# First attention of a fused two-block kernel: two heads on the upper and lower half of TensorE's rows, with the planner's costs changed to match

## The chip, the cores and the metric

One Trainium2 chip, all 8 cores. Each core computes one of the eight sequences (512 tokens, 128 features) with the same program and the same weights; no core talks to another. The metric is the device time of the slowest core in microseconds (us); lower is better. The kernel before took 216.13 us (median of 3 runs, 213.44 to 216.83).

## The reference, cut to what matters

The change sits in the first attention: 16 heads of width 8, a softmax over 512 keys, values shared by all heads.

```python
xn = _ln(x, g1, b1)
q = _lin(xn, Wq, bq).reshape(b, n, H, HD) / np.sqrt(HD)      # H = 16, HD = 8
k = _lin(xn, Wk, bk).reshape(b, n, H, HD)
score = jax.nn.softmax(jnp.einsum('bihd,bjhd->bhij', q, k), axis=-1)
v = _lin(xn, Wv, bv).reshape(b, n, R, HD)                    # R = 8
out = jnp.einsum('bhij,bjrd->bihrd', score, v)
...                                   # softmax over R, output projection, a small MLP
```

Behind it stand two layers of local attention (8 heads of 64, window 64), each with its own MLP, and two layernorms around the whole.

## The kernel before, in words

**Splitting q and k.** Scores are computed from bf16 parts: each projection is split into three bf16 pieces, and a head's 8 numbers become 48 rows (`ROWS`) of products of pieces. Two further rows (`MAX_ROWS`) carry the row maximum, so one head takes 50 rows. Two heads make a **slot**; there are 8 slots. Head 0 of a slot lives in rows 0 to 63 and head 1 in rows 64 to 127 of `k_stack`. There are two copies of q: `q_stack0` holds head 0 in rows 0 to 63 and zeros below, `q_stack1` the reverse. A matmul of either with the whole `k_stack` uses all 128 rows, and the zeros drop the other head. Both copies, and `k_stack`, are filled with zeros first (L1166 on VectorE, L1397 and L1406 on GpSimd). Slots 0 to 3 are laid out by matmuls with a 0/1 matrix (`spread`) and copied from PSUM by `lay_k`, `lay_q` and `lay_q_end` (L1006, L1013, L1240; one copy for each half of q). Slots 4 to 7 go through a scratch in DRAM (`spill`, `stack`).

**The steps of the search.** For each of 4 query tiles `k` and 8 slots `s`:

- `max s k` (TensorE, L834): 2 matmuls of 512 columns, one for each head, into the two banks of a pair of PSUM banks.
- `rowmax s k` (VectorE, L1247): reduces both banks, and frees the pair.
- `gsplit g k` (GpSimd), `gturn g k` (TensorE) and two `gcopy g k r` (ScalarE, L1018), for a group `g` of two slots: the negated maximum is split, turned and written into two rows of q.
- `st s k` (TensorE, L847): 8 matmuls of 128 columns, the scores transposed, into a pair of banks; here the maximum is already subtracted.
- `probs s k` (ScalarE, L1026): one exponential over both banks, 1024 elements a partition.
- `pv s k` (TensorE, L857): 16 matmuls on the left or right 64 columns of the array; then `raw s k` (ScalarE, L1031) copies the result.

When a tile's 8 slots are done, its "end" steps follow (`rden` to `ln3_norm`), then tile by tile the local layers (`h_turn`, `qk`, ... `mlp2`, `x_next`).

**What sets the order.** A list scheduler (`Plan.order`) writes one order for each engine from costs in nanoseconds given in `plan_search` and `plan_local`. Of the steps that are ready it takes the one with the earliest start; where starts are equal, as when several steps wait for the same PSUM pair, it takes the lowest rank. Ranks are the planned position plus tables of numbers by step (`TAKEN` and its relatives; `max` has -0.06 there and `pv` 3.455). PSUM has four pairs of banks; `max` and `st` take a whole pair. Each engine then works strictly in its order. `TILING` names how a step uses the array (all of it, columns, rows), and the planner adds `RETILE = 20` ns where it changes.

Of the kernel before, what the change touches and what calls it, by code (L numbers as in the profile page):

```python
# [45 lines left out]
MAX_ROW, MAX_ROWS = 0, 2  # L46
BLOCK = P // 2


# [108 lines left out]
def taken(name):  # L158
# [3 lines left out]
    if stage:  # L162
# [5 lines left out]
        if tile % 2:  # L168
# [4 lines left out]

TILING = {"pv": "columns", "o": "columns", "h_turn": "whole", "gturn": "whole", "max": "whole", "st": "whole",
          "s": "whole", "proj": "whole", "x_turn": "whole", "att_turn": "whole", "n2_turn": "whole", "qkT": "whole",
# [197 lines left out]
def laid(s):  # L373

    return [(lay_of(s), s, 0), ("lay_q_end", s, 1), ("lay_k", s)]

# [10 lines left out]
def plan_search(p, at):  # L387
# [38 lines left out]
    for s in range(SPREAD):  # L426
        for a in (1, 0):
            step(-0.45 + 0.05 * s if s < 2 else -0.1)
            add(("spread", s, a), "PE", 660, [("low", a), ("load_spread", s // 2)], "one",
                ("lay_k", s) if a else [(lay_of(s), s, 0), ("lay_q_end", s, 1)])  # L430
            if a:
                add(("lay_k", s), "ACT", 690, [("spread", s, a)])
            else:
                add((lay_of(s), s, 0), "DVE" if s < 2 else "ACT", 690, [("spread", s, a)])
                add(("lay_q_end", s, 1), "ACT", 690, [("spread", s, a), ("fill_q",)])
    for g in range(SPREAD // 2, QUADS):
        step(-0.45 + 0.2 * g)
        for a in (1, 0):
            add(("stack", a, g), "SP", 950,
                [("spill", 0), ("spill", 1), ("stack", 0, g - 1) if a and g > SPREAD // 2 else None, ("fill_q",)], land=3000)  # L440

# [5 lines left out]
    for k in range(T):  # L447
        for g in range(QUADS):
            slots = (2 * g, 2 * g + 1)
            step(0.25 * k + 0.06 * g)  # L450
            for s in slots:
                add(("max", s, k), "PE", 427, ([("stack", a, g) for a in range(2)] if s >= SPREAD else laid(s))
                    + [("rowmax", s, k - 1) if k else None, step_before("gsplit", g, k, STEP_BUFFERS)], "two", ("rowmax", s, k))
                add(("rowmax", s, k), "DVE", 1220, [("max", s, k)])
# [7 lines left out]
            for s in slots:  # L462
                add(("st", s, k), "PE", 435, [("gcopy", g, k, r) for r in range(2)]
                    + [slot_before("pv", s, k, PROBS_BUFFERS)], "two", ("probs", s, k))
# [158 lines left out]
def build(nc, t, out):  # L623
    ctx = ExitStack()
    with ctx:
# [34 lines left out]

        s_fills, s_heat, s_zero = semaphore("fills"), semaphore("heat"), semaphore("zero")
        pairs = [ctx.enter_context(nc.psum_tensor(f"pair{i}", [P, 2, S], F32))[:, :, :] for i in range(BANKS // 2)]
# [106 lines left out]
        fills = [(neg_half[:, :], -0.5), (wv[:, RV:RAWC], 0.0), (bias_v[:, RV:RAWC], 1.0), (ks[:, :, :].bitcast(F32), 0.0)]  # L769
        late_fills = {"fill_q": [(qs[1][:, :, :].bitcast(F32), 0.0)],  # L770
                      "clear": [(gb[:, :, :, :].bitcast(F32), 0.0), (ahead[:, 0:1], 0.0), (ahead[:, P + 1:], 0.0)],
                      "wipe": [(q_t[:, :, :, :, :], 0.0), (h_t[64:P, 0:1], 0.0), (v_mix[:, :, :, :], 0.0)]}
# [3 lines left out]
        with nc.Block() as block:  # L776

            @block.tensor
            def _(pe):
# [14 lines left out]
                for name in orders["PE"]:  # L794
# [32 lines left out]
                    elif kind == "max":  # L827
# [5 lines left out]
                        for r in range(2):  # L833
                            m = mm(z[:, r, :], qs[r][:, s, j * P:(j + 1) * P], ks[:, s, :])  # L834
                    elif kind == "gturn":
# [5 lines left out]
                    elif kind == "st":  # L841
# [133 lines left out]
            def _(act):  # L975
# [3 lines left out]
                for name in orders["ACT"]:  # L979
# [22 lines left out]
                    elif kind == "lay_k":  # L1002
                        s, = ix
                        act.wait_ge(*upto("spread", s, 1))
                        act.wait_ge(s_fills, len(fills))
                        m = A(ks[:, s, :], bank("spread", s, 1), ACT.Identity, bias=cols[:, ONES_COL:ONES_COL + 1])  # L1006
                    elif kind == "lay_q_end":
                        s, r = ix
                        act.wait_ge(*upto("spread", s, 0))
                        act.wait_ge(s_zero, 1)  # L1010
                        act.wait_ge(*upto("fill_q"))
                        rr = slice(BLOCK * r, BLOCK * r + BLOCK)
                        m = A(qs[r][rr, s, :], bank("spread", s, 0)[rr, :], ACT.Copy)  # L1013
                    elif kind == "gcopy":
                        g, k, r = ix
                        act.wait_ge(*upto("gturn", g, k))
                        rr = slice(BLOCK * r + MAX_ROW, BLOCK * r + MAX_ROW + MAX_ROWS)
                        m = A(qs[r][rr, 2 * g:2 * g + 2, k * P:(k + 1) * P],  # L1018
                              bank("gturn", g, k)[rr, 0:2 * P].rearrange("p (u n) -> p u n", u=2), ACT.Copy)
# [110 lines left out]
            def _(dve):  # L1130
# [34 lines left out]

                dve.memset(qs[0][:, :, :].bitcast(F32), 0.0).then_inc(s_zero, 1)  # L1166
                for name in orders["DVE"]:
# [67 lines left out]
                    elif kind == "lay_q":  # L1235
                        s, r = ix
                        dve.wait_ge(*upto("spread", s, 0))
                        dve.wait_ge(s_zero, 1)
                        rr = slice(BLOCK * r, BLOCK * r + BLOCK)
                        m = dve.tensor_copy(qs[r][rr, s, :], bank("spread", s, 0)[rr, :])  # L1240
                    elif kind == "rowmax":
# [305 lines left out]
            def _(sp):  # L1547
                for name in orders["SP"]:
# [5 lines left out]
                    elif kind == "load_search":  # L1554
                        sp.wait_ge(s_fills, len(fills))
                        for dst, src in search_loads:
# [20 lines left out]
                    elif kind == "stack":  # L1577
                        a, g = ix
                        sp.wait_ge(*upto("spill", a))
                        sp.wait_ge(s_fills, len(fills))  # L1580
                        sp.wait_ge(s_zero, 1)
                        sp.wait_ge(*upto("fill_q"))
                        for r in range(2):
                            h = heads_of(2 * g)[r]
                            here = slice(BLOCK * r + row_of(0), BLOCK * r + row_of(0) + ROWS)
                            sp.dma_start(stack((ks if a else qs[r])[here, 2 * g:2 * g + 2, :]),
                                         scratch[a, :, :, h:h + 2, :].rearrange("c d h n -> (c d) (h n)")).then_inc(s, 16)
# [90 lines left out]
```

## Time and profile before

| | |
|---|---|
| median of 3 runs | 216.13 us (213.44, 216.13, 216.83) |
| span of the profiled execution, slowest core | 212.0 us (8 cores: 208.1 to 212.0) |
| TensorE matmul | busy 193.8 us, 91% |
| VectorE | busy 164.4 us, 78% |
| ScalarE | busy 151.7 us, 72% |
| GpSimd | busy 108.9 us, 51% |
| search (first `max` to last `pv`) | about 21 to 111.5 us |

The span is from the first to the last instruction of a core; the rest of a run's time lies around it, and runs differ. The profiled execution's own time is not listed apart from its span, so the span of 212.0 us is set beside the median of 216.13 us: 4.1 us lie between them. A busy TensorE means that matmuls are in flight; their ends are modelled, so distances between starts say more than durations.

### The profile page before, as it was taken

How to read it: one execution, taken by the hardware profiler on the slowest of the kernel's cores; microseconds unless marked ns; L12 is line 12 of the kernel's file. 1: busy time of each engine (PE TensorE's matmuls, PEld its weight loads, DVE VectorE, ACT ScalarE, POOL GpSimd, SP SyncE). 2: the span in 40 equal slices, each digit the busy share in tenths (PEclk: the TensorE clock that was granted, in tenths of full speed). 3: DMA queues.
4: the chain of work that ended last, by engine and by line, in shares of the span. 5: the costliest groups of instructions: out<-in, count | busy, mean ns of one | idle time of the engine just before them, and what ended most of it. 6: DMA issues, size and time to landing. Idle time of an engine off the chain costs nothing. (4 is left out here: it accounts for less than half of the span.)

```text
span 212.0 us, 6332 instructions; the slowest of 8 cores (208.1 to 212.0 us)
## 1 busy us (share of the span) xinstructions
PE 193.8 (91%) x2325; PEld 146.9 (69%) x2325; DVE 164.4 (78%) x357; ACT 151.7 (72%) x404; POOL 108.9 (51%) x189
## 2 busy tenths in 40 slices
PE   7497999869999999998999998999999999998991
PEld 2262557648676889688688676668669866877991
DVE  4857999772998774492786888899988799986494
ACT  2145677826777778768796978698878989698840
POOL 4639750100371355296784678753687039733362
PEclk9669999979999999999999999999999999999999
DMA  4987845874000000020000022000120001201001
GB/s 108 136 227 168 169 116 112 246 235 165 9 3 3 3 3 3 0 53 3 2 3 5 4 48 49 1 3 0 26 53 2 2 16 36 51 5 25 3 9 43
DMA packets 9050, 11.37 MB, mean 54 GB/s; under 512 B 1550, under 2 KB 6200, under 8 KB 9020
## 3 DMA queue, kind: packets, MB, share of 16 engines
q1 hardware_dynamic: 8588, 10.75, 21.1%
q8 instruction: 20, 0.33, 0.7%
q10 hardware_dynamic: 432, 0.21, 0.4%
q14 instruction: 10, 0.08, 0.1%
HBM read 7.29 MB, written 1.84 MB: 43 GB/s over the span
## 5 line engine op out<-in xcount | busy, mean ns | idle before, releaser
L1247 DVE TENSOR_REDUCE gm<-pair 128x2 f32<-128x1024 f32 x32 | 37.5, 1214 | 4.7 <-PE pair L781 4.4
L781 PE MATMUL pair<-vt,probs 128*64 128x65 f32 x1024 | 36.8, 226 | 2.4 <-issue 2.4
L781 PEld LDWEIGHTS pair<-vt,probs 128*64 128x64 f32 x1024 | 32.7, 139 | 8.7 <-issue 5.1
L977 ACT ACTIVATE probs<-pair 128x1024 f32<-128x1024 f32 x32 | 32.5, 1025 | 6.0 <-PE pair L781 5.9
L1386 POOL TENSOR_TENSOR rn<-rn,neg_half 128x8 f32<-128x8 f32 x16 | 27.9, 1746 | 1.3
L977 ACT ACTIVATE wexp<-pair,wm 128x128 f32<-128x128 f32 x64 | 22.7, 377 | 4.1 <-DVE wm L1317 3.9
L781 PE MATMUL pair<-wqkv,h_t 128*128 128x512 f32 x48 | 24.0, 609 | 0.4 <-ACT h_t L977 0.2
L1132 DVE TENSOR_TENSOR work<-pair,rot 128x512 f32<-128x512 f32 x32 | 21.2, 680 | 0.0
L781 PE MATMUL pair<-q_stack,k_stack 128*128 128x128 bf16 x256 | 19.3, 222 | 0.3 <-issue 0.2
L781 PE MATMUL pair<-k_stack,q_stack 128*128 128x512 bf16 x64 | 18.1, 396 | 0.6 <-ACT k_stack L977 0.4
L1467 POOL CAST gb<-gm 128x4 bf16<-128x4 f32 x16 | 3.3, 207 | 29.7 <-DVE gm L1247 29.6
L781 PEld LDWEIGHTS pair<-q_stack,k_stack 128*128 128x128 bf16 x256 | 15.3, 98 | 3.5 <-issue 1.5
L977 ACT ACTIVATE q_stack<-pair 2x256 bf16<-2x256 f32 (+1 forms) x38 | 15.2, 405 | 3.4 <-PE pair L781 2.9
L781 PEld LDWEIGHTS pair<-k_t,q_t 128*128 128x128 f32 x128 | 16.8, 192 | 0.6
L781 PE MATMUL pair<-k_t,q_t 128*128 128x128 f32 (+1 forms) x128 | 16.8, 274 | 0.0
L977 ACT ACTIVATE raw<-pair 128x130 f32<-128x130 f32 x32 | 9.0, 284 | 9.3 <-PE pair L781 9.0
L1514 POOL TENSOR_SCALAR rn<-ss 128x8 f32<-128x8 f32 x16 | 4.8, 301 | 20.8 <-DVE ss L1291 20.6
L977 ACT ACTIVATION_READ_ACCUMULATOR wexp<-pair,wm 128x1 f32 x64 | 13.9, 217 | 0.0
L781 PE MATMUL pair<-rest_k,w 128*114 128x128 f32 (+1 forms) x96 | 13.6, 278 | 0.0
L1132 DVE TENSOR_TENSOR work<-work 128x512 f32<-128x512 f32 (+3 forms) x21 | 12.8, 608 | 0.2
L1132 DVE TENSOR_TENSOR wexp<-wexp,wsum 128x512 f32<-128x512 f32 x16 | 12.4, 772 | 0.5
L977 ACT ACTIVATE work<-pair 128x512 f32<-128x512 f32 x16 | 9.7, 604 | 3.7 <-PE pair L781 3.5
(165 smaller groups left out, 427.1 us busy)
## 6 DMA issues: line engine op xcount, KB each, us to landing
v_mix<-v_nat SPq DMA_DIRECT2D x14, 128.0 KB, 2.3
wqkv<-in_wqkv SPq DMA_DIRECT2D x2, 768.0 KB, 9.0
spread<-in_spread SPq DMA_DIRECT2D x2, 384.0 KB, 9.0
parts_scratch<-shared SPq DMA_DIRECT2D x2, 384.0 KB, 5.1
w<-in_w SPq DMA_DIRECT2D x2, 341.0 KB, 8.5
parts_scratch<-shared SPq DMA_DIRECT2D x2, 256.0 KB, 5.3
work<-in_tables SPq DMA_DIRECT2D x1, 512.0 KB, 5.2
wo<-in_wo SPq DMA_DIRECT2D x2, 256.0 KB, 7.2
```

Source lines behind the costliest of these rows:

```text
L781: return pe.matmul(b_out, lhsT, rhs, start=start, stop=stop, skip_group_check=True)
L977: return act.activation(dst, src, fn, **kw)
L1132: return dve.tensor_tensor(dst, a, b, op)
L1247: m = dve.tensor_reduce(gm[:, i % STEP_BUFFERS, s % 2, :], bank("max", s, k), AX, ALU.max, negate=True)
L1386: return pool.tensor_tensor(dst, a, b, op)
L1467: pool.tensor_copy(high, here).then_inc(sem(name), 1)
L1514: pool.tensor_scalar(x, ss[:, j % 2, here], 1e-24, None, ALU.max).then_inc(sem(name), 1)
```

## The change

Only one `q_stack` remains. Both heads' q stand in it, in rows 0 to 49 and 64 to 113, as in `k_stack`. Each matmul of `max` and `st` now reads only its own head's 50 rows of both operands (`half_of(r)`), without zero padding: head 0 uses the upper half of the array's rows, head 1 the lower. Two of three zero fills and the waits on them are gone (the fill that is left covers half of q), a slot's q is laid by one copy of 128 partitions in place of two of 64, and `load_search` no longer waits for the fills. The planner is told `max` 225 ns instead of 427, `st` 290 instead of 435, and "rows" for both. The tables of ranks stay as they were.

```diff
+USED = MAX_ROWS + ROWS
-TILING = {..., "max": "whole", "st": "whole",
+TILING = {..., "max": "rows", "st": "rows",
-    p.add(("fill_q",), "POOL", 1750, [("ln1_rstd", 1)])
-    return [(lay_of(s), s, 0), ("lay_q_end", s, 1), ("lay_k", s)]
+    return [(lay_of(s), s), ("lay_k", s)]
-                add((lay_of(s), s, 0), "DVE" if s < 2 else "ACT", 690, [("spread", s, a)])
-                add(("lay_q_end", s, 1), "ACT", 690, [("spread", s, a), ("fill_q",)])
+                add((lay_of(s), s), "DVE" if s < 2 else "ACT", 690, [("spread", s, a)])
-                add(("max", s, k), "PE", 427, ...
+                add(("max", s, k), "PE", 225, ...
-                add(("st", s, k), "PE", 435, ...
+                add(("st", s, k), "PE", 290, ...
-        qs, ks = [sb(f"q_stack{r}", [P, SLOTS, S], BF16) for r in range(2)], sb("k_stack", [P, SLOTS, S], BF16)
+        qs, ks = sb("q_stack", [P, SLOTS, S], BF16), sb("k_stack", [P, SLOTS, S], BF16)
+        half_of = lambda r: slice(BLOCK * r, BLOCK * r + USED)
-        fills = [..., (ks[:, :, :].bitcast(F32), 0.0)]
-        late_fills = {"fill_q": [(qs[1][:, :, :].bitcast(F32), 0.0)],
+        fills = [..., (qs[:, SPREAD:, :].bitcast(F32), 0.0)]
-                            m = mm(z[:, r, :], qs[r][:, s, j * P:(j + 1) * P], ks[:, s, :])
+                            m = mm(z[:, r, :], qs[half_of(r), s, j * P:(j + 1) * P], ks[half_of(r), s, :])
-                                m = mm(z[:, r, j * P:(j + 1) * P], ks[:, s, j * P:(j + 1) * P], qs[r][:, s, k * P:(k + 1) * P])
+                                m = mm(z[:, r, j * P:(j + 1) * P], ks[half_of(r), s, j * P:(j + 1) * P],
+                                       qs[half_of(r), s, k * P:(k + 1) * P])
-                dve.memset(qs[0][:, :, :].bitcast(F32), 0.0).then_inc(s_zero, 1)
-                        sp.wait_ge(s_fills, len(fills))      # ahead of load_search
```

The new costs change the order of many steps. First place, TensorE between query tiles 1 and 2. `k_stack,q_stack 128x512 x2` is one `max`, `q_stack,k_stack 128x128 x8` one `st`, `vt,probs` one `pv`, `identb,gb` one `gturn`. Before:

```order
L781 MATMUL pair<-q_stack,k_stack 128x128 x8
L781 MATMUL pair<-identb,gb 66x128 x2
L781 MATMUL pair<-k_stack,q_stack 128x512 x4
L781 MATMUL pair<-vt,probs 64x65 x16
L781 MATMUL pair<-q_stack,k_stack 128x128 x8
L781 MATMUL pair<-k_stack,q_stack 128x512 x4
L781 MATMUL pair<-vt,probs 64x65 x16
L781 MATMUL pair<-q_stack,k_stack 128x128 x8
L781 MATMUL pair<-k_stack,q_stack 128x512 x4
L781 MATMUL pair<-identb,gb 66x128 x2
L781 MATMUL pair<-vt,probs 64x65 x16
```

And now, at the same place:

```order
L780 MATMUL pair<-q_stack,k_stack 128x128 x24
L780 MATMUL pair<-identb,gb 66x128 x2
L780 MATMUL pair<-vt,probs 64x65 x16
L780 MATMUL pair<-q_stack,k_stack 128x128 x8
L780 MATMUL pair<-identb,gb 66x128 x2
L780 MATMUL pair<-k_stack,q_stack 128x512 x2
L780 MATMUL pair<-vt,probs 64x65 x16
L780 MATMUL pair<-q_stack,k_stack 128x128 x8
L780 MATMUL pair<-k_stack,q_stack 128x512 x22
L780 MATMUL pair<-identb,gb 66x128 x8
L780 MATMUL pair<-vt,probs 64x65 x16
```

Where at most two `max` steps stood between two `pv` steps, eleven `max` (22 matmuls) and four `gturn` now stand between `pv 1 1` and `pv 2 1`. On VectorE, at the place that answers to it (`gm<-pair` is a `rowmax`, `s<-raw` an `attsum`), before:

```order
L1247 TENSOR_REDUCE gm<-pair 128x2 x2
L1263 TENSOR_REDUCE lmax<-logit 128x16
L1247 TENSOR_REDUCE gm<-pair 128x2 x2
L1267 TENSOR_REDUCE lsum<-lexp 128x16
L1269 RECIPROCAL lrec<-lsum 128x16
L1247 TENSOR_REDUCE gm<-pair 128x2 x2
L1257 TENSOR_REDUCE s<-raw 128x64
```

and now:

```order
L1256 TENSOR_REDUCE lmax<-logit 128x16
L1240 TENSOR_REDUCE gm<-pair 128x2 x12
L1260 TENSOR_REDUCE lsum<-lexp 128x16
L1262 RECIPROCAL lrec<-lsum 128x16
L1240 TENSOR_REDUCE gm<-pair 128x2 x2
L1250 TENSOR_REDUCE s<-raw 128x64 x2
```

Twelve `rowmax` steps of query tiles 2 and 3 stand together, ahead of the rest of tile 0's end. Counted over TensorE's whole order, the way the array is used (all, columns, rows) changes 80 times before and 128 times now. In the local layers, `h_turn 1 0`, the first step of layer 1, moves from place 197 of TensorE's 327 steps to place 220, behind nine `mg` steps of layer 0's MLP that now stand together.

## Rows read from the trace of the kernel before

**Rows 1.** Busy us of each engine (x instructions) by stretch, then PEclk, DMA share, GB/s.

```profile
46.00:50.00 4.00, 4.00 (x67) 2.99 (x67) 2.35 (x2) 2.15 (x5) 0.41 (x2) 0.73 0.94 338
50.00:76.00 26.00, 25.80 (x479) 19.62 (x475) 20.62 (x30) 19.53 (x41) 8.37 (x25) 1.00 0.03 10
76.00:109.00 33.00, 32.13 (x578) 26.69 (x578) 20.85 (x45) 26.10 (x64) 21.98 (x33) 1.00 0.05 11
109.00:200.00 91.00, 86.33 (x812) 68.36 (x813) 76.51 (x182) 76.12 (x243) 51.60 (x71) 1.00 0.09 19
```

**Rows 2.** Groups by line and form: busy us, mean ns, idle before.

```profile
L1247 DVE TENSOR_REDUCE gm<-pair 128x2 f32<-128x1024 f32 x32 | 37.5, 1214 | 4.7 <-PE pair L781 4.4
...
L977 ACT ACTIVATE probs<-pair 128x1024 f32<-128x1024 f32 x32 | 32.5, 1025 | 6.0 <-PE pair L781 5.9
```

**Rows 3.** TensorE in order of time, 50 to 59 us: start, length.

```profile
50.97 1.15 PE L781 MATMUL pair<-vt,probs 128*64 128x65 f32 x32
52.05 0.62 PE L781 MATMUL pair<-q_stack,k_stack 128*128 128x128 bf16 x8
...
56.08 1.15 PE L781 MATMUL pair<-vt,probs 128*64 128x65 f32 x32
57.16 0.62 PE L781 MATMUL pair<-q_stack,k_stack 128*128 128x128 bf16 x8
57.62 1.03 PE L781 MATMUL pair<-k_stack,q_stack 128*128 128x512 bf16 x4
58.48 0.27 PE L781 MATMUL pair<-identb,gb 128*66 128x128 bf16 x2
58.69 1.15 PE L781 MATMUL pair<-vt,probs 128*64 128x65 f32 x32
```

**Rows 4.** TensorE: two `pv` in a row, and full-array f32 matmuls.

```profile
75.93 2.09 PE L781 MATMUL pair<-vt,probs 128*64 128x65 f32 x64
77.95 0.62 PE L781 MATMUL pair<-q_stack,k_stack 128*128 128x128 bf16 x8
...
150.58 1.06 PE L781 MATMUL pair<-wo,o_f 128*128 128x128 f32 x8
151.47 1.02 PE L781 MATMUL pair<-wqkv,h_t 128*128 128x512 f32 x2
```

**Rows 5.** TensorE behind a gap, 44 to 49 us.

```profile
44.02 0.62 PE L781 MATMUL pair<-vt,probs 128*64 128x65 f32 x13 [2.39 <-issue]
44.57 0.92 PE L781 MATMUL pair<-q_stack,k_stack 128*128 128x128 bf16 x8
45.29 1.91 PE L781 MATMUL pair<-k_stack,q_stack 128*128 128x512 bf16 x4
46.99 0.42 PE L781 MATMUL pair<-identb,gb 128*66 128x128 bf16 x2
47.34 1.50 PE L781 MATMUL pair<-vt,probs 128*64 128x65 f32 x32
48.78 0.62 PE L781 MATMUL pair<-q_stack,k_stack 128*128 128x128 bf16 x8
```

**Rows 6.** VectorE in order of time, from 61 us.

```profile
61.36 2.35 DVE L1247 TENSOR_REDUCE gm<-pair 128x2 f32<-128x1024 f32 x2
63.62 0.68 DVE L1257 TENSOR_REDUCE s<-raw 128x64 f32<-128x512 f32 x1
```

**Rows 7.** VectorE's and GpSimd's fills, and ScalarE's copies of q at the start.

```profile
1.22 1.76 DVE L1166 MEMSET q_stack<- 128x2048 f32 x1 [1.22 <-PEq L1671]
...
4.55 0.49 DVE L1137 BATCH_NORM_STATS2 stats<-x_in 128x6 f32<-128x128 f32 x2 [1.56 <-DMA x_in<-in_x]
...
7.51 1.80 POOL L1406 MEMSET q_stack<- 128x2048 f32 x1
...
24.34 2.96 ACT L977 ACTIVATE q_stack<-pair 64x512 bf16<-64x512 f32 x6
```

More of the change, by code:

```diff
@@ L170, in taken @@
     return more
-TILING = {"pv": "columns", "o": "columns", "h_turn": "whole", "gturn": "whole", "max": "whole", "st": "whole",
+TILING = {"pv": "columns", "o": "columns", "h_turn": "whole", "gturn": "whole", "max": "rows", "st": "rows",
           "s": "whole", "proj": "whole", "x_turn": "whole", "att_turn": "whole", "n2_turn": "whole", "qkT": "whole",
@@ L429, in plan_search @@
             add(("spread", s, a), "PE", 660, [("low", a), ("load_spread", s // 2)], "one",
-                ("lay_k", s) if a else [(lay_of(s), s, 0), ("lay_q_end", s, 1)])
+                ("lay_k", s) if a else (lay_of(s), s))
             if a:
@@ L439, in plan_search @@
             add(("stack", a, g), "SP", 950,
-                [("spill", 0), ("spill", 1), ("stack", 0, g - 1) if a and g > SPREAD // 2 else None, ("fill_q",)], land=3000)
+                [("spill", 0), ("spill", 1), ("stack", 0, g - 1) if a and g > SPREAD // 2 else None], land=3000)
     step(0.12)
@@ L451, in plan_search @@
             for s in slots:
-                add(("max", s, k), "PE", 427, ([("stack", a, g) for a in range(2)] if s >= SPREAD else laid(s))
+                add(("max", s, k), "PE", 225, ([("stack", a, g) for a in range(2)] if s >= SPREAD else laid(s))
                     + [("rowmax", s, k - 1) if k else None, step_before("gsplit", g, k, STEP_BUFFERS)], "two", ("rowmax", s, k))
@@ L462, in plan_search @@
             for s in slots:
-                add(("st", s, k), "PE", 435, [("gcopy", g, k, r) for r in range(2)]
+                add(("st", s, k), "PE", 290, [("gcopy", g, k, r) for r in range(2)]
                     + [slot_before("pv", s, k, PROBS_BUFFERS)], "two", ("probs", s, k))
@@ L658, in latest @@
             return max((upto(*name) for name in names), key=lambda reached: reached[1])
-        s_fills, s_heat, s_zero = semaphore("fills"), semaphore("heat"), semaphore("zero")
+        s_fills, s_heat = semaphore("fills"), semaphore("heat")
         pairs = [ctx.enter_context(nc.psum_tensor(f"pair{i}", [P, 2, S], F32))[:, :, :] for i in range(BANKS // 2)]
@@ L768, in build @@
             layer_loads += [(w2[l][0:n, c, :], t["w2"][l, o:o + n]) for c, (o, n) in enumerate(HCH)]
-        fills = [(neg_half[:, :], -0.5), (wv[:, RV:RAWC], 0.0), (bias_v[:, RV:RAWC], 1.0), (ks[:, :, :].bitcast(F32), 0.0)]
-        late_fills = {"fill_q": [(qs[1][:, :, :].bitcast(F32), 0.0)],
-                      "clear": [(gb[:, :, :, :].bitcast(F32), 0.0), (ahead[:, 0:1], 0.0), (ahead[:, P + 1:], 0.0)],
+        fills = [(neg_half[:, :], -0.5), (wv[:, RV:RAWC], 0.0), (bias_v[:, RV:RAWC], 1.0), (qs[:, SPREAD:, :].bitcast(F32), 0.0)]
+        late_fills = {"clear": [(gb[:, :, :, :].bitcast(F32), 0.0), (ahead[:, 0:1], 0.0), (ahead[:, P + 1:], 0.0)],
                       "wipe": [(q_t[:, :, :, :, :], 0.0), (h_t[64:P, 0:1], 0.0), (v_mix[:, :, :, :], 0.0)]}
@@ L1004, in _ @@
                         act.wait_ge(*upto("spread", s, 1))
-                        act.wait_ge(s_fills, len(fills))
                         m = A(ks[:, s, :], bank("spread", s, 1), ACT.Identity, bias=cols[:, ONES_COL:ONES_COL + 1])
                     elif kind == "lay_q_end":
-                        s, r = ix
+                        s, = ix
                         act.wait_ge(*upto("spread", s, 0))
[L1010 to L1013, printed above, removed]
+                        m = A(qs[:, s, :], bank("spread", s, 0), ACT.Copy)
                     elif kind == "gcopy":
@@ L1017, in _ @@
                         rr = slice(BLOCK * r + MAX_ROW, BLOCK * r + MAX_ROW + MAX_ROWS)
-                        m = A(qs[r][rr, 2 * g:2 * g + 2, k * P:(k + 1) * P],
+                        m = A(qs[rr, 2 * g:2 * g + 2, k * P:(k + 1) * P],
                               bank("gturn", g, k)[rr, 0:2 * P].rearrange("p (u n) -> p u n", u=2), ACT.Copy)
@@ L1235, in _ @@
                     elif kind == "lay_q":
-                        s, r = ix
+                        s, = ix
                         dve.wait_ge(*upto("spread", s, 0))
-                        dve.wait_ge(s_zero, 1)
-                        rr = slice(BLOCK * r, BLOCK * r + BLOCK)
-                        m = dve.tensor_copy(qs[r][rr, s, :], bank("spread", s, 0)[rr, :])
+                        m = dve.tensor_copy(qs[:, s, :], bank("spread", s, 0))
                     elif kind == "rowmax":
@@ L1585, in _ @@
                             here = slice(BLOCK * r + row_of(0), BLOCK * r + row_of(0) + ROWS)
-                            sp.dma_start(stack((ks if a else qs[r])[here, 2 * g:2 * g + 2, :]),
+                            sp.dma_start(stack((ks if a else qs)[here, 2 * g:2 * g + 2, :]),
                                          scratch[a, :, :, h:h + 2, :].rearrange("c d h n -> (c d) (h n)")).then_inc(s, 16)
```

2 lines of the change are left out of this document (removed).

## The prediction, made before the run

> **What bounds the kernel now.** I read the busy time of each engine by stretch first. From 50 to 76 us TensorE is busy 25.80 of 26 us, from 76 to 109 us 32.13 of 33 us; VectorE has 20.62 and 20.85 us there, ScalarE 19.53 and 26.10 [rows 1]. So the search is bound by TensorE, and what it no longer has to do there should come off the time. The local stretch, 109 to 200 us, shows TensorE at 86.33 of 91 us with VectorE and ScalarE at 76 us each [rows 1]: there it is dense too, with nothing in it that the change makes cheaper. It moves forward or back as a block with the end of the search. The groups say what the search's other engines must do: 32 `rowmax` of 1.21 us and 32 `probs` of 1.03 us [rows 2].
>
> The order of time on TensorE gives costs by the distance of starts, which are safer than durations. `max` x4 (two steps) runs from 57.62 to the next start at 58.48: 0.43 us a step, 0.215 a matmul. `st` from 57.16 to 57.62: 0.46 us for 8 matmuls. A `pv` between other steps takes 56.08 to 57.16, 1.08 us [rows 3]; two in a row take 75.93 to 77.95, 1.01 us each [rows 4], so leaving "columns" costs 0.07. A `gturn` that is followed by `pv` takes 0.21 (58.48 to 58.69) for two matmuls of 128 columns, which are 0.11 at the 0.055 a matmul of `st`: entering "columns" costs 0.10 [rows 3]. I take 0.085 us for a change of use.
>
> **The change, part by part.**
>
> *Two heads side by side.* No row shows two row halves at work. The nearest rows are the column halves of `pv`: 32 records in 1.01 us, 32 ns each for 65 columns [rows 4]. Full-array f32 matmuls take (151.47 - 150.58)/8 = 0.111 us a record of 128 columns [rows 4], so 56 ns for 65. The halves run in 0.57 of the serial time. Applied to `max`: 0.43 becomes 0.25, saved 0.18. Applied to `st`: 0.26; its floor is 8 x 32 ns = 0.25, and each small matmul loads 128 columns of weights of its own, so I take 0.29, saved 0.17. The sum is 32 x 0.18 + 32 x 0.17 = 5.8 + 5.4 = 11.2 us. Bounds: nothing, if row halves don't overlap, and 32 x (0.215 + 0.23) = 14.2 us if they halve exactly.
>
> *More changes of use.* The order has 128 in place of 80: 48 x 0.085 = 4.1 us given back. Changes to and from "rows" are not in the trace; bounds are 0 and twice that, 8.2 us. The Trainium skill, in "TensorEngine Tiling (Array Packing)", Key Properties, says that a change of tiling mode drains TensorE; the 0.07 and 0.10 us of rows 3 and 4 are the size of that here, four to five times the 20 ns that the planner books.
>
> *The eleven maxima in a row.* This is what decides. Behind `pv 1 1` TensorE now has `st 4 1`, eleven `max`, four `gturn`, and only then `pv 2 1`. A `max` needs a free pair of banks, and a pair comes free when VectorE has reduced it. Two `rowmax` take 61.36 to 63.62, 1.13 us each when fed [rows 6]. So the queue advances at 1.13 us a `max`, though a `max` costs TensorE 0.25. `pv 2 1`, ready long before, stands behind them, and with it all `probs`, since the banks of the next `st` are in use.
>
> Step by step, from the end of `pv 7 0`, call it T: `raw` and three `probs` (0.3 + 3 x 1.03, and 0.4 of handing over) until `max 0 2` gets a pair at T + 3.8. `rowmax 0 2` follows. `max 1 2` stands behind `pv 1 1` and `st 4 1`, which waits for `probs 3 1` and two `gcopy`: its `rowmax` starts at about T + 6.7. From there nine `rowmax` (`1 2` to `3 3`, on whose banks the last `gturn` waits) are 9 x 1.13 = 10.2 us, and 0.4 for the turn: `pv 2 1` at T + 17.3. Before, T was 52.05 and `pv 2 1` began at 58.69, T + 6.6 [rows 3]. In the 17.3 us TensorE now does 13 `max` (3.3), 5 `st` (1.5), 2 `pv` (2.0), 6 `gturn` (0.7) and 9 changes (0.8): 8.2 us. Idle: 9.2 us, in a stretch that had next to none [rows 1]. Bounds: 6 us, if `probs` and copies come quicker than I lined them up, and 11, if each `rowmax` takes its full 1.21 us and the start of the queue slips too.
>
> *The clock behind it.* After a gap of 2.39 us and before 49 us, `st` took 0.72 (44.57 to 45.29), two `max` 1.70, `gturn` 0.35, `pv` 1.44 [rows 5]: 4.2 us where rows 3 give 0.46 + 0.86 + 0.21 + 1.08 = 2.6. The granted clock was 0.73 over 46 to 50 us [rows 1]. TensorE busy for a quarter of some 10 us should bring that again: 1.7 us, between 0 and 3.
>
> *The start.* ScalarE loses four copies of q; six entries take 2.96 us from 24.34, right ahead of the first `probs` [rows 7]. But the first `probs` also waits for `rowmax 1 0`, and that now stands behind the five instructions of `out_fold` on VectorE, some 1.5 us. The fills lie beside waits: VectorE's, 1.22 to 2.98, ends before x has landed at 4.55, and GpSimd's of 1.80 at 7.51 comes while VectorE is busy [rows 7]; if that cover were gone they would cost 1.8 us each. `load_search` starts up to 0.4 us sooner. SP's scratch transfers wait for the same spills. Taken as 0, bounds -1.5 and +0.5.
>
> *The local order.* `h_turn 1 0` goes from place 197 to 220, behind nine `mg` in a row; qk of layer 1 then comes as a block. The engines' totals don't change, so only bubbles cost. I take +1 us; bounds -3 and +5, since 5% of the 91 us is all that TensorE has free there [rows 1].
>
> **Sum:** -11.2 + 4.1 + 9.2 + 1.7 + 0 + 1.0 = +4.8 us. On the span of the profiled execution, 212.0 us, that is 216.8; on the median of 216.1, 4.1 us above that span, **220.9 us**, 2.2% slower. A measurement of this kernel can tell about 2% from no change, so this lies near its edge.
>
> **Rivals.**
>
> *The lead pays back (faster).* In the queue VectorE runs ahead by six `rowmax`, 6.8 us. If the later search and the local layers lack VectorE and not TensorE, then the idle 9.2 us and the clock's 1.7 are only work done earlier, and what stays is -11.2 + 4.1 + 1.0 = -6.1: 210.0 us. It decides from the point where VectorE waits for nothing from 76 us on. Against it: VectorE is busy for 20.85 of 33 us there and TensorE for 32.13 [rows 1].
>
> *Half of it.* The queue's idle time is nearer 6 us, the halves nearer the ideal 14.2, and a part of VectorE's lead is used later. Some 5 us less than the forecast: 216 us.
>
> *Row halves don't overlap.* Then -11.2 falls away. The queue's idle time shrinks by what its 13 `max` and 5 `st` keep, 3.2 us: 216.1 + 4.1 + 6.0 + 1.7 + 1.0 = 228.9 us. Against it: column halves do overlap [rows 4].
>
> *The local order breaks.* If the nine `mg`, with their `gelu` and ScalarE's copies, leave VectorE and TensorE without layer 1 for one more chain, +4 on the forecast: 224.9 us. It shows as idle time on TensorE over 1 us between `mlp2 0 0` and the first `wexp` of layer 1.
>
> *Small matmuls bound by their issue.* The 8 matmuls of `st` start 0.057 us apart [rows 3]. If that is what each costs whatever rows it uses, `st` stays at 0.46: +5.4, 226.3 us. Against it: 32 ns a record in `pv` [rows 4]. The Trainium skill, "TensorE: Matmul & The Clock Gate", under "Wait — 56ns, not 53.3ns?", gives about 62 ns a matmul where the decoding is done in software; by that rule `st` would gain nothing and the time would be 226.3, and the trace disagrees with 32 ns.
>
> **How the numbers follow.** Forecast 0.48, lead pays back 0.14, half of it 0.18, local order 0.10, no overlap 0.06, issue 0.04. The predicted time is the forecast's, 220.9. Its own range, by the bounds of the queue (6 to 11), the clock (0 to 3) and the changes of use, is 216 to 226. The whole range must leave out at most 2 in 10: 212.5 to 226.5 leaves out the lead that pays back fully and most of no overlap. Faster by over 2% (under 211.8): most of the first rival, 0.13. Slower by over 2% (over 220.4): half of the forecast and a little more, 0.28, with local order, no overlap and issue, 0.19: 0.47. Within 2%: 0.40.
>
> **What would show it.** In the profile of the changed kernel: two matmuls of `max` starting within 20 ns of each other and a step in 0.22 to 0.27 us (overlap); `st` at 0.25 to 0.32 us; `gturn` next to `max` or `st` at about 0.2 in place of 0.11 (changes). Between 45 and 70 us a stretch of 10 to 12 us with `rowmax` back to back, `max` one by one at 1.1 to 1.2 us, TensorE busy for less than half, ScalarE nearly without `probs`, and a granted clock well under 1 (queue and clock). From 76 us on TensorE back at 95%, the last `pv` 3 to 5 us later than 111.5. The forecast is wrong if `pv 2 1` begins less than 12 us after `pv 7 0` ends, or if the time from the last `pv` to the end differs by more than 3 us from before's 100 us.

## The result, and the profile after

The changed kernel takes 241.24 us (median of 4 runs, 240.25 to 242.14) against 215.06 us for the kernel before (4 runs): ratio 1.123, 95% interval 1.115 to 1.130. That is 26 us slower. The forecast of 220.9 us had the sign and missed the size, and the time lies outside its range of 212.5 to 226.5. Some executions fall into a slower state, in which the cores of one die take longer; the times given from here on are medians of the others.

The row halves do overlap. TensorE in order of time, in the changed kernel (start, length):

```profile
42.87 0.40 PE L780 MATMUL pair<-q_stack,k_stack 50*128 50x128 bf16 x8
43.10 0.59 PE L780 MATMUL pair<-k_stack,q_stack 50*128 50x512 bf16 x4
43.62 0.30 PE L780 MATMUL pair<-identb,gb 128*66 128x128 bf16 x2
43.85 1.15 PE L780 MATMUL pair<-vt,probs 128*64 128x65 f32 x32
```

By the distance of starts, an `st` takes 0.23 us (0.46 in [rows 3]), and two `max` take 0.52 us with the change of use behind them (0.86 in [rows 3]). Could a matmul of 50 rows simply be a shorter one? Two cuts through the two `max` at 43.10, the first up to 43.31 and the second up to 43.33, show the first two matmuls and then all four:

```profile
43.10 0.38 PE L780 MATMUL pair<-k_stack,q_stack 50*128 50x512 bf16 x2
43.10 0.59 PE L780 MATMUL pair<-k_stack,q_stack 50*128 50x512 bf16 x4
```

The records of the first two, one of each head, start within 4 ns of each other, and the next two start 216 ns later and end 0.21 us later. That is what one padded matmul of 512 columns takes in [rows 3] (0.215 us). So a matmul of 50 rows isn't shorter; two of them run at once.

The queue of eleven `max` stands where it was expected:

```profile
56.55 1.15 PE L780 MATMUL pair<-vt,probs 128*64 128x65 f32 x32
57.97 0.40 PE L780 MATMUL pair<-q_stack,k_stack 50*128 50x128 bf16 x8 [0.27 <-ACT q_stack L977]
...
61.06 0.39 PE L780 MATMUL pair<-k_stack,q_stack 50*128 50x512 bf16 x2 [0.36 <-DVE gm L1240]
62.19 0.39 PE L780 MATMUL pair<-k_stack,q_stack 50*128 50x512 bf16 x2 [0.74 <-DVE gm L1240]
63.32 0.61 PE L780 MATMUL pair<-k_stack,q_stack 50*128 50x512 bf16 x2 [0.74 <-DVE gm L1240]
...
67.84 0.64 PE L780 MATMUL pair<-identb,gb 128*66 128x128 bf16 x4 [0.52 <-DVE gm L1240]
69.04 0.68 PE L780 MATMUL pair<-identb,gb 128*66 128x128 bf16 x4 [0.56 <-DVE gm L1240]
69.64 2.00 PE L780 MATMUL pair<-vt,probs 128*64 128x65 f32 x32
71.58 0.61 PE L780 MATMUL pair<-q_stack,k_stack 50*128 50x128 bf16 x8
```

Each `max` starts 1.13 us behind the last and waits for a `rowmax` (`DVE gm`). `pv 2 1` begins at 69.64, and then takes 1.94 us where 1.08 was usual [rows 3].

Here the stretches are drawn by the changed kernel's own marks: its last `pv` starts at 116.77 and ends at about 118.8. Columns as in [rows 1]:

```profile
50.00:76.00 26.00, 19.66 (x329) 12.96 (x328) 20.51 (x23) 14.58 (x33) 7.48 (x23) 0.80 0.01 3
76.00:118.00 42.00, 41.08 (x808) 32.22 (x806) 25.60 (x57) 33.81 (x75) 23.82 (x40) 1.00 0.04 9
118.00:200.00 82.00, 67.41 (x510) 51.50 (x507) 62.02 (x138) 54.51 (x166) 41.32 (x53) 0.92 0.06 13
200.00:240.00 40.00, 31.46 (x323) 26.36 (x321) 25.77 (x76) 25.89 (x92) 15.17 (x29) 0.96 0.11 24
```

The first row is the queue: 25.80 us busy of 26 became 19.66 [rows 1]. The second is as dense as before. The surprise is in the last two. Behind the last `pv` the kernel before has 100.5 us (111.5 to 212.0), the changed one 121.3 us, for the same work. TensorE is idle for 23.1 of 122 us there (122 - 67.41 - 31.46), at a granted clock of 0.92 and 0.96, where the kernel before had 1.00 and 86.33 busy of 91 [rows 1]. So 20.8 of the 28.1 us between the two profiled spans (212.0 and 240.1) were lost in a stage in which the change makes nothing dearer. The other 7.3 us were lost by the last `pv` (111.5 and 118.8). What TensorE waits for behind the last `pv`, from 118 us to the end (us in total, times, longest):

```profile
PE pair L783 <- POOL work L1379: 4.9, 3, 4.2
PE pair L780 <- ACT k_t L977: 2.9, 3, 1.3
PE pair L783 <- DVE nrm L1142: 2.7, 1, 2.7
PE pair L780 <- DVE gate L1339: 1.7, 2, 0.8
PE pair L780 <- ACT o_f L977: 1.5, 1, 1.5
```

### The profile page after: what moved, and what is told of

It reads as the page before. It is cut to its first block, busy times and chain, and to the rows that moved or that the text cites. A ratio compares the mean times of both kernels' runs of the same rounds, so it can differ in the third digit from the quotient of the medians.

```text
span 240.1 us, 6291 instructions; the slowest of 8 cores (232.1 to 240.1 us)
## 1 busy us (share of the span) xinstructions
PE 196.6 (82%) x2324; PEld 144.2 (60%) x2325; DVE 164.3 (68%) x356; ACT 150.8 (63%) x400; POOL 106.1 (44%) x188
## 4 chain that ended last, share of the span: by engine, by line
PE 39%; DVE 22%; ACT 15%; issue 10%; POOL 6%; DMA 4%; SPq 2%; POOLq 0%; ACTq 0%; DVEq 0%
PE pair L780 35%; DVE work L1128 8%; ACT wexp L977 6%; DMA k_stack<-in_under 4%; PE pair L783 4%; DVE gm L1240 4%; DVE ss L1284 3%; ACT work L977 1%; POOL rn L1379 1%; SPq L1549 1%; ACT p_t L977 1%; POOL raw L1379 1%; ACT L977 1%; ACT probs L977 1%; DVE wexp L1128 1%
## 5 line engine op out<-in xcount | busy, mean ns | idle before, releaser
L780 PE MATMUL pair<-vt,probs 128*64 128x65 f32 x1024 | 39.0, 233 | 3.4 <-issue 3.4
L780 PEld LDWEIGHTS pair<-vt,probs 128*64 128x64 f32 x1024 | 34.7, 145 | 8.2 <-issue 5.0
L1128 DVE TENSOR_TENSOR work<-pair,rot 128x512 f32<-128x512 f32 x32 | 20.8, 679 | 3.1 <-ACT work L977 3.1
L977 ACT ACTIVATE q_stack<-pair 2x256 bf16<-2x256 f32 (+1 forms) x34 | 12.8, 383 | 9.7 <-PE pair L780 9.1
L780 PE MATMUL pair<-k_t,q_t 128*128 128x128 f32 (+1 forms) x128 | 18.5, 292 | 0.0
L783 PE MATMUL pair<-ident,work 128*128 128x128 f32 x65 | 11.5, 305 | 6.0 <-POOL work L1379 4.9
L780 PE MATMUL pair<-k_stack,q_stack 50*128 50x512 bf16 x64 | 11.9, 410 | 5.0 <-DVE gm L1240 4.1
L977 ACT ACTIVATE q_t<-pair 64x512 f32<-64x512 f32 x16 | 9.5, 591 | 9.6 <-PE pair L783 9.5
L780 PE MATMUL pair<-q_stack,k_stack 50*128 50x128 bf16 x256 | 12.9, 223 | 3.1 <-issue 2.1
L783 PEld LDWEIGHTS pair<-ident,work 128*128 128x128 f32 x65 | 8.1, 156 | 8.7 <-DVE work L1128 4.3
L1310 DVE TENSOR_REDUCE wm<-pair 128x4 f32<-128x512 f32 x16 | 10.7, 685 | 3.8 <-PE pair L780 3.8
```

Of the source, the lines that this page charges most:

```text
L780: return pe.matmul(b_out, lhsT, rhs, start=start, stop=stop, skip_group_check=True)
L783: return pe.transpose(dst, src, ident[:, :])
L977: return act.activation(dst, src, fn, **kw)
L1128: return dve.tensor_tensor(dst, a, b, op)
L1310: m = dve.tensor_reduce(wm[:, j % 2, w * PAIRS:(w + 1) * PAIRS], bank("s", l, j, w).rearrange("p (c k) -> p c k", c=PAIRS), AX, ALU.max, n ...
```

## The experiments

Most of the kernels below have the changed code or the padded one as it is, and differ only in the order that each engine's steps stand in. "Old order" is that of the kernel before, "new order" that of the changed kernel. The order, with the PSUM banks of each step, is written out as a table and read in place of the planner's. The edit in these runs is this line and the tables. Where two orders are joined, every step that the first one has started by the named step comes in its order, and each engine's other steps follow in the second's:

```diff
-    p.order()
+    set_orders(p)        # ORDERS, banks and what each bank waits for: written out
```

To read them, one table. From each core's own trace I took the end of the last `pv` of the search and what is left of its span; the values are medians of the eight cores of one execution. Times are medians of executions, which go by the slowest core. "Layer 1" is the second of the two local layers; its first step is `h_turn 1 0`.

| code, order | last `pv` ends | from there to the end | time |
|---|---|---|---|
| padded, old (before) | 108.8 | 100.4 | 215.0 to 215.7 in the sets of runs |
| rows, new (changed) | 118.2 | 120.0 | 241.2 |
| rows, old | 107.4 | 100.4 | 211.7 |
| padded, new | 118.5 | 120.0 | 242.3 |
| rows, new up to `pv 1 1`, then old | 108.2 | 100.4 | 214.2 |
| rows, new up to `pv 2 1`, then old | 116.8 | 100.4 | 222.3 |
| rows, new up to last `pv`, then old | 114.6 | 103.2 | 223.4 |
| rows, new up to `mg 0 0 0`, then old | 113.9 | 108.1 | 228.7 |
| rows, new up to layer 1, then old | 114.9 | 110.9 | 229.8 |
| rows, old up to last `pv`, then new | 105.9 | 124.3 | 236.2 |
| rows, planner with `st` at 435 | 113.3 | 100.2 | 218.0 |

The third column is steadier than the second: among the cores of one kernel it varies by up to 0.2 us in the rows that read 100.2 or 100.4, and by up to 2.1 us in the others, where the second varies by 4 to 9.

**The code without the order, the order without the code.**

> The changed code, with the step orders and banks of the kernel before written out (its steps for the removed fill and copies dropped). Theory 'order' (the row halves gain what was forecast, and the 26 us are lost by the new order): 215.1 - 11.2 for the overlap + 3.7 for 43 more changes of the array's use (123 against 80, at 0.085) = 207.6, 204 to 211; the last pv ends at 103 to 107 us and the time from there to the end stays 100 +- 2. Rival 'row halves' (the shorter search matmuls themselves do harm, by a lower clock or a slower change of use): 225 or more with the granted clock under 0.91 over the run. Rival 'old queue needed its length': 213 to 217, the gain lost again by ScalarE's and VectorE's pace.

Measured: 211.71 us, ratio 0.982 (0.976 to 0.988). That is 3.9 us faster than the kernel before by the ratio, and 3.3 us by the medians and by the mean span of all cores (210.4 and 207.1). The time is past the 204 to 211 of "order", and the last `pv` just past its 103 to 107. The stage behind the last `pv` is back at 100.4 us.

> The kernel before (zero-padded halves, both fills and all copies), with the order and banks of the changed kernel written out. Theory 'order': the order alone loses what was lost, and without the overlap more: 241.2 + 11.2 - 4 for changes of use that this code doesn't have = 248, 243 to 253. If the search after the queue is bound by VectorE and ScalarE rather than TensorE, 241 to 243. Rival 'row halves': 213 to 222, since the order is then harmless. The last pv to the end is 118 to 124 us by 'order', 98 to 103 by the rival.

Measured: 242.33 us, ratio 1.124 (1.116 to 1.132), the same as with the row halves (1.123). The whole loss is there without one matmul being changed. The two runs together settle the cause of the 26 us: it is the order, with the PSUM banks that go with it. They also show that in the new order the row halves gain nothing, which neither number of "order" had said (its side branch, 241 to 243 if TensorE does not bind, is what came).

**Where in the order.** First the halves of the kernel crossed:

> The changed code with its own order up to the start of the last pv of the search, and every step left over in the order of the kernel before. Theory 'local order' (20.8 of the 26 us are lost behind the last pv, by the order there): last pv ends at 118 to 120, and 100 to 103 us more give 219 to 223. Rival 'the search leaves the local stage badly set up' (too few local steps done by then, or a low clock carried over): 232 to 241, with 113 to 121 us behind the last pv.

Measured: 223.41 us, ratio 1.039 (1.029 to 1.049): 103.2 us behind the last `pv`. "Local order" holds, with the time 0.4 us past its range and a last `pv` at 114.6, ahead of the 118 to 120 expected.

> The changed code with the order of the kernel before up to the start of the last pv, and every step left over in the new order. Theory 'local order': last pv ends at 103 to 107 as in the run with the old order alone, and 118 to 122 us more give 222 to 228. Rival 'the search's order sets the local stage': 205 to 211, the local stage takes 100 to 103 us behind it.

Measured: 236.24 us, ratio 1.096 (1.087 to 1.104), past the 222 to 228 of "local order". The last `pv` comes at 105.9, earlier than in any other run with the full `rowmax`, and 124.3 us follow: 4 more than in the changed kernel, and past the 118 to 122 expected. TensorE's waits from 108 us on in this run are those of the changed kernel, the longest of them to the tenth of a microsecond:

```profile
PE pair L1238 <- POOL work L1834: 4.7, 2, 4.2
PE pair L1235 <- ACT k_t L1432: 3.2, 4, 1.3
PE pair L1238 <- DVE nrm L1597: 2.7, 1, 2.7
```

With the old order throughout, from 109 to 210 us, the longest are:

```profile
PE pair L1238 <- DVE work L1583: 1.1, 4, 0.4
PE pair L1238 <- DVE x_b L1597: 0.7, 2, 0.5
PE pair L1235 <- issue: 0.6, 2, 0.3
```

So the waits belong to the order of the local steps, wherever the search stands.

Then the cut was moved through the new order, step by step.

> The changed code in its own order up to the start of pv 1 1, the step ahead of the queue of eleven max, and in the order of the kernel before from there. Theory 'queue' (the queue is what the new order's search loses): the same as the old order throughout, 211.7 +- 2, since the end of pv 7 0 came no later in the new order. Rival 'spread over the search' (the new order loses as much in its first 55 us and in its later search): 214 to 217.

Measured: 214.18 us (213.79 to 216.98, 7 runs), ratio 1.000 (0.995 to 1.006). By the time this is the lower end of "spread over the search". By the cores it lies between the two theories: in the profiled execution the last `pv` ends at 108.2, 0.8 later than with the old order, and the mean span of the cores over all these runs is 209.5 us against 207.1. So the new order ahead of the queue loses some 1 to 2.5 us, and not nothing. The cores of the profiled execution fall into two groups, spans of 205.7 to 207.0 and of 210.2 to 212.2, and the time goes by the slowest. The two groups part at the stalls that the profile calls "issue" (below).

> The same with the cut behind the queue, at the start of pv 2 1: the queue of eleven max is in it, and the rest is in the old order. Theory 'queue': 9.2 idle and about 1.5 of low clock behind it, of which the rowmax that are then done ahead give back 3 to 5: 211.7 + 6 to 8 = 218 to 220, and the run with the cut at the last pv (223.4) loses no more than 4 over this one. Rival 'the lead pays back': 211 to 214, because the search behind is bound by rowmax, which the queue has run ahead. Rival 'spread over the search': 214 to 216.

Measured: 222.29 us, ratio 1.037 (1.028 to 1.046). The queue of eleven `max` costs 8.1 us of time (214.2 to 222.3), 7.5 us by the mean span of the cores (209.5 to 216.9) and 8.6 us at the last `pv` (108.2 to 116.8). The time is past the 218 to 220 of "queue". "The lead pays back" (211 to 214) falls: the run that keeps the new order for the rest of the search (the run above with 223.41) has its last `pv` only 2.2 us sooner.

> The changed code in its own order up to the start of mg 0 0 0 (144 us in the changed kernel's trace), and in the old order from there. TensorE of the changed kernel idles 4.6 us from 118 to 144, of the kernel before 1.3 in the like stretch. Theory 'layer 1' (the loss is made by what comes behind the start of layer 1): 223.4 + 3 = 226, 224 to 228. Rival 'layer 0' (the loss is made by tile 0's late MLP step, which lies ahead of this cut): 231 to 241.

Measured: 228.72 us, ratio 1.071 (1.058 to 1.083), above the 224 to 228 of "layer 1" and below the 231 of "layer 0". 108.1 us follow the last `pv`.

> The same with the cut at the start of h_turn 1 0, the first step of layer 1 (160.9 us in the changed kernel's trace). Theory 'layer 1': 1.4 us more of idle than with the cut at mg 0 0 0: 225 to 230, and the 12 to 16 us left of the loss are made by the order behind this cut, by the step at 175 us that waits for GpSimd's scale_q. Rival 'layer 0' (by the time that layer 1 begins the loss is made: it began 8 to 9 us later than it should): 236 to 241.

Measured: 229.75 us, ratio 1.070 (1.062 to 1.079): 110.9 us follow the last `pv`. Neither theory alone: of the 19.6 us that the stage lost (100.4 to 120.0), 2.8 are there with the cut at the last `pv`, 4.9 more by `mg 0 0 0`, 2.8 by the start of layer 1, and 9.1 come of the order behind it.

The last of these has the largest wait. These are the changed kernel's rows for GpSimd between layer 0 and layer 1, and then for TensorE:

```profile
156.96 0.46 POOL L1379 TENSOR_TENSOR yb<-yb,rows 128x128 f32<-128x128 f32 x1 [0.73 <-issue]
166.19 0.25 POOL L1507 TENSOR_SCALAR rn<-ss 128x8 f32<-128x8 f32 x1 [8.78 <-DVE ss L1284]
...
177.08 2.42 POOL L1379 TENSOR_TENSOR work<-work,rn 128x512 f32<-128x512 f32 x2 [0.46 <-DVE work L1128]
```

```profile
175.17 0.30 PE L780 MATMUL pair<-kept,ahead 128*32 128x64 f32 x2
179.65 1.09 PE L783 MATMUL pair<-ident,work 128*128 128x128 f32 x4 [4.17 <-POOL work L1379]
```

GpSimd has nothing for 8.8 us. Then come one `rnorm` (1.67 us) and `scale_q 1 0`, three more `rnorm`, and only then `scale_q 1 2` and `scale_q 1 1` (the last row). TensorE has `qkT 1 1 0` next, which waits for `scale_q 1 1`, and stands for 4.2 us. In GpSimd's new order two steps of tile 2, `rnorm 1 2 0` and `scale_q 1 2`, stand ahead of `scale_q 1 1`; in the old order it follows its own `rnorm 1 1 1` with one short step between.

Is the wait made by the late start of layer 1? In TensorE's old order `h_turn 1 0` has place 197, in the new one place 221 (the 220 named ahead, counted as the 197 is), when most of layer 0 is done. The cuts part the two. With the cut at `mg 0 0 0` it has place 199, with the cut at `h_turn 1 0` place 221, as late as in the changed kernel: that, with the other steps of layer 0 between the two cuts, costs 2.8 us (108.1 to 110.9). GpSimd has nothing for 8.1 us in the second of these runs too, but behind the gap it works in the old order, and of the 4.9 us for which TensorE waits for `POOL work` in the changed kernel 0.5 are left:

```profile
PE pair L1238 <- POOL work L1834: 0.5, 2, 0.3
```

So the 9.1 us come of the order of the steps behind the late start and not of the lateness alone. Which of those steps make them, beyond this wait, and whether the same order would cost as much behind an early start, no run shows.

**One number of the planner.**

> The changed code with one number of its plan put back: st is given the 435 of the kernel before in place of 290. The order it then makes has layer 1's first step at place 196 of TensorE, as the kernel before has (the changed kernel has it at 220), and no more than 5 max in a row. Theory 'order, moved by this number': near the run with the old order written out, 211.7: 209 to 216. Rival 'other places of the order matter as much': 220 or more.

The edit:

```diff
-                add(("st", s, k), "PE", 290, ...
+                add(("st", s, k), "PE", 435, ...
```

Measured: 217.97 us, ratio 1.016 (1.003 to 1.029), 23 us faster than the changed kernel by one number, though past the upper end of 216 and below the rival's 220. The stage behind the last `pv` is back at 100.2 us; the search is not (last `pv` 113.3 against 107.4), although no more than five `max` stand in a row. So the cost told for `st` alone moved the local order, and the search has more than one order that loses.

**Why the row halves gained 3.9 us and not 7 to 11.** TensorE in the run with the changed code in the old order:

```profile
50.00:76.00 26.00, 24.08 (x496) 17.45 (x495) 21.92 (x31) 19.42 (x40) 9.62 (x28) 0.93 0.02 5
76.00:109.00 33.00, 30.79 (x567) 23.62 (x564) 20.82 (x47) 26.52 (x65) 22.18 (x32) 1.00 0.05 10
109.00:200.00 91.00, 86.36 (x787) 68.43 (x784) 76.52 (x185) 75.91 (x244) 50.45 (x71) 1.00 0.09 19
```

TensorE's busy time over the whole span is 186.4 us where it was 193.8, so 7.4 us are gone; but the stretches that were 25.80 of 26 and 32.13 of 33 [rows 1] now have room. As medians of the eight cores, from 28 us to 130 us TensorE waits 4.1 us for VectorE (1.3 before), 2.8 us for "issue" (1.8) and 2.8 us for the rest (0.8). These three take back 5.8 of the 7.4 us, and the last `pv` ends 1.4 us earlier (108.8 to 107.4). Is VectorE the new bound? Two kernels take work from it; both leave out half of the maximum, so their results are not the reference's:

```diff
-  gm[:, i % STEP_BUFFERS, s % 2, :], bank("max", s, k), AX
+  gm[:, i % STEP_BUFFERS, s % 2, :], bank("max", s, k)[:, :, 0:S // 2], AX
...
-  bank("st", s, k), ACT.Exp)
+  bank("st", s, k), ACT.Exp, scale=1.0 / 64)
```

> The kernel before with VectorE's rowmax over the first 256 of 512 columns of each head (0.68 in place of 1.21 us by the 128x512 reductions, 17 us less work for VectorE in the search), and the exponent of probs scaled by 1/64 to keep it finite: the maxima and so the result are not the reference's. It is the base for the same edit in the row-half code. Theory 'VectorE swallowed the overlap': TensorE is the bound of this code's search, so this gains 0 to 4: 211 to 215. Rival: VectorE bounds the padded search too: 205 to 209.

> The changed code in the old order, with the same short rowmax and scaled exponent. Theory 'VectorE swallowed the overlap' (the row halves took 7 us of busy time from TensorE, and 4 from the kernel, since the search then waits for rowmax): 7 to 11 less than the padded code with the short rowmax, 202 to 206. Rival 'the overlap goes to something else' (stalls that the records call issue, ScalarE's probs and copies): 3 to 5 less than it, 207 to 211.

Measured: padded 213.47 us, ratio 0.991 (0.986 to 0.995); rows 209.78 us, ratio 0.972 (0.961 to 0.983). The groups, padded and then rows:

```profile
L1247 DVE TENSOR_REDUCE gm<-pair 128x2 f32<-128x512 f32 x32 | 20.9, 685 | 16.8 <-PE pair L781 16.8
```

```profile
L1695 DVE TENSOR_REDUCE gm<-pair 128x2 f32<-128x512 f32 x32 | 20.9, 684 | 12.3 <-PE pair L1235 12.2
```

`rowmax` went from 1.21 to 0.68 us, 16.6 us less for VectorE. The times differ by 3.7 us, as with the full `rowmax` (3.3 to 3.9), which is the rival's number. By the mean span of the cores over all runs the row halves gain 5.0 us here (209.3 to 204.3) and 3.3 with the full `rowmax` (210.4 to 207.1); the 1.7 us between them have a standard error of about 1.0, worked out from the scatter of the runs, so this doesn't decide it either. The waits say which part is whose: TensorE's wait for VectorE doesn't rise here (1.2 and 1.3 us, where it rose from 1.3 to 4.1), while the rest, for ScalarE and GpSimd, still rises from 0.8 to 2.6. So VectorE takes some of the lost gain, up to 2.8 us by its wait, and others take some 2 us whatever VectorE does; what share of the time each is worth stays open.

**How the halves overlap.**

> The changed code in the old order, with the eight matmuls of an st made for the first head and then for the second, in place of turn by turn. Theory 'the two halves work at the same time': the 256 small matmuls are busy for 18 to 20 us again, as padded, in place of 12.3, and TensorE has 186.4 + 6 to 7 of busy time; the kernel takes 211.7 + 0 to 5. Rival 'a matmul of 50 rows is a shorter matmul': they stay at 12 to 13 us, and the time at 211.7 +- 1.

```diff
-                        for j in range(T):
-                            for r in range(2):
+                        for r in range(2):
+                            for j in range(T):
                                 m = mm(z[:, r, j * P:(j + 1) * P], ks[half_of(r), s, j * P:(j + 1) * P],
```

Measured: 212.27 us, ratio 0.987 (0.976 to 0.998), which overlaps with the run it is made from. The small matmuls padded, then in turn by turn order, and then head by head:

```profile
L781 PE MATMUL pair<-q_stack,k_stack 128*128 128x128 bf16 x256 | 19.3, 222 | 0.3 <-issue 0.2
```

```profile
L1235 PE MATMUL pair<-q_stack,k_stack 50*128 50x128 bf16 x256 | 12.3, 221 | 0.4 <-DVE gm L1695 0.2 <-ACT q_stack L1432 0.2
```

```profile
L1235 PE MATMUL pair<-q_stack,k_stack 50*128 50x128 bf16 x256 | 12.7, 223 | 0.2 <-ACT q_stack L1432 0.2
```

The order of issue makes next to no difference: the 18 to 20 us of the theory are wrong, and both numbers are those of the rival, by which a matmul of 50 rows is a shorter one. Its reason is excluded by the `max` steps above, where two matmuls of 512 columns start together and the next two follow after the full 0.216 us. What fails is the theory's step that matmuls issued one head after the other can't go in pairs. Three cuts through one `st` of this run, 10, 50 and 90 ns long from its start at 57.35:

```profile
57.35 0.23 PE L1235 MATMUL pair<-q_stack,k_stack 50*128 50x128 bf16 x1
57.35 0.24 PE L1235 MATMUL pair<-q_stack,k_stack 50*128 50x128 bf16 x2
57.35 0.29 PE L1235 MATMUL pair<-q_stack,k_stack 50*128 50x128 bf16 x4
```

The second matmul's record ends 10 ns behind the first's, so the two started nearly together (13 ns apart by their records, 3 ns in turn by turn order), and the next two follow about 50 ns later. The eight still go in pairs, though the first four are all of one head. Whether a pair is one matmul of each head, so that the later head's are taken ahead, or two of the same, the records don't tell.

## Why the prediction was wrong, step by step

- **Two heads side by side (-11.2).** The overlap held: `max` and `st` went to half (0.43 to 0.22 and 0.46 to 0.23), so by distances of starts the upper bound of 14.2 came and not the value taken. What failed is the sentence ahead of it, that what TensorE no longer does "should come off the time". It came off by 3.9 us (2.7 to 5.3) in the old order and by nothing in the new one (1.124 against 1.123). A stretch at 99% busy says that TensorE binds now, not that the next engine has room for 7 us more.
- **More changes of use (+4.1).** One change costs 0.09 us by the two `max` above (0.52 less 2 x 0.216), close to the 0.085 taken; their sum wasn't measured alone. The rule of the Trainium skill, "TensorEngine Tiling (Array Packing)", Key Properties, that a change of mode drains TensorE, fits this. TensorE's busy time fell by 7.4 us in the old order, and -11.2 with 43 more changes at 0.085 is -7.5; that agreement is luck, since the halves gave 14 and busy time counts overlapping records and a slower clock as well.
- **The eleven maxima (+9.2) and the clock (+1.7).** The mechanism and the place held. `pv 2 1` began 17.4 us behind the end of `pv 7 0` (52.28), where 17.3 was worked out; TensorE was busy for 10.96 of 17.30 us, so the idle time is 6.3 and not 9.2: the record of a `max` that stands alone is 0.39 us where 0.25 was reckoned, and 0.61 from 63.32 on, where the granted clock was 0.50 (63.3 to 69.6; 0.81 over the whole stretch). The condition "TensorE busy for less than half" missed by this. The 4.6 us behind it had 0.59; the rows of [rows 5] that the term is worked out from differ by 1.6 and not 1.7. Together the terms are 10.9; the cut measured 8.6 at the last `pv` and 8.1 in the time, and 2.2 us come back by the last `pv`. The rival in which the lead pays back is excluded by the same run.

```profile
52.30:69.60 17.30, 10.96 (x144) 5.71 (x142) 14.78 (x16) 8.17 (x17) 3.84 (x16) 0.81 0.01 2
69.60:74.20 4.60, 4.60 (x86) 4.01 (x86) 2.03 (x4) 3.63 (x10) 2.30 (x6) 0.59 0.01 4
```

- **The start (0).** T was 52.05 and is 52.28 on the profiled cores. The whole order ahead of the queue, with the cut at `pv 1 1`, cost 0.8 us at the last `pv` and 2.4 us in the mean span of the cores, which is past the bound of +0.5.
- **The search as a whole.** The first four terms make +3.8 us at the last `pv`. It came 7.3 us later on the profiled cores and 9.4 us later by the medians (108.8 to 118.2). The overlap did not come off there either: in the new order the last `pv` ends at 118.5 with the padded code and at 118.2 with the row halves.
- **The local order (+1, bounds -3 and +5): this step failed.** It measured +19.6 us as the cores' median (100.4 to 120.0), 17.8 us in the time between the new order throughout and the same with the old local order (241.2 to 223.4). The upper bound came from "5% of the 91 us is all that TensorE has free there". Free time bounds what can be gained; nothing bounds what an order can lose, since each wait that isn't covered adds idle time. The rival "local order breaks" named the mechanism and the sign, with +4 on the forecast and a chance of 0.10; it looked for one gap at the start of layer 1. There are losses in every part of the stage, and a lower granted clock beside them: of the 20.8 us on the profiled cores, TensorE's busy time for the same work makes 6.6 (91.5 to 98.1), at a granted clock of 0.93 in place of 1.00, and idle time 14.2.
- **The row halves without overlap, and small matmuls bound by their issue.** Both excluded: 0.23 us for the eight matmuls of an `st`. The Trainium skill's figure of 62 ns a matmul with decoding in software ("TensorE: Matmul & The Clock Gate", "Wait — 56ns, not 53.3ns?") would be an estimated 0.50 us for the eight; the trace, with 0.23, disagrees.

The forecast was right that the order decides, and looked for it at the one place where the steps had visibly piled up.

## What to carry to other kernels

When an edit changes costs that a scheduler works with, price the new order in the whole program, not only at the edited stage: here the code alone is worth -3.9 us and its side effect on the order +29.5. Keep the order fixed while the code is tried, and change it as a step of its own. Free time in a dense stage doesn't bound what it can lose by a new order. Read every engine's new order and not TensorE's alone: the longest wait here came of GpSimd's, where two steps of a later tile stand ahead of the one that TensorE needs.

## What the runs showed of the hardware

- The stalls called "issue" on TensorE, in which it waits for nothing that the profile shows, come between 30 and 53 us, up to 4.3 us at a time, on some cores and not on others, with one program. On the profiled core of the changed kernel:

```profile
35.08 0.34 PE L780 MATMUL pair<-vt,probs 128*64 128x65 f32 x4
38.80 1.47 PE L780 MATMUL pair<-vt,probs 128*64 128x65 f32 x28 [3.39 <-issue]
...
47.64 0.52 PE L780 MATMUL pair<-q_stack,k_stack 50*128 50x128 bf16 x9 [2.13 <-issue]
```

  Between 28 and 130 us their sum on its eight cores is 0.5 to 5.8 us, and the cores with 0.5 to 1.0 end their search 5 to 7 us ahead of those with 4.6 to 5.8. Since the slowest core counts, an order that is better by the median may not be better by the time. What they are was not tried.
- Two heads on two halves of the rows take 0.22 us for two matmuls of 512 columns where they took 0.43, and 0.23 us for eight of 128 where they took 0.46. The second holds, within 10 ns, when four matmuls of one head are issued ahead of four of the other.
- The best kernel here with the full `rowmax` is the changed code in the old order, 1.8% faster than the kernel before (ratio 0.982, 0.976 to 0.988).
